# A delta-rule triangle solve on VectorE: two slots per token in place of four experts

### What is the reference?

```python
scores = softmax(h @ Wgate); rw, sel = top_k(scores, 2)      # 4 experts, 2 per token
w_full = zeros(..., E).at[sel].set(rw / sum(rw)); m = w_full > 0
q, k = l2norm(silu(h @ Wq)), l2norm(silu(h @ Wk)); v = silu(h @ Wv)   # 8 heads of 64
beta_e = beta * m; g_e = where(m, g, 0)                      # per expert
def step(S, x):                                              # scan over 31 tokens
    S = S * exp(gt)
    delta = (vt - einsum('bhk,ebhkv->ebhv', kt, S)) * bt
    S = S + kt * delta
    return S, einsum('bhk,ebhkv->ebhv', qt * scale, S)
core = einsum('ble,eblhv->blhv', w_full, o)                  # then norm, gate, Wo
```

### What does the change do?

A token has chosen two experts, so each column (token t) becomes two slots. A triangle is now "row s by two slots of each later token", 29 tokens wide on VectorE (58 columns); the last two tokens (four columns) of both heads are GpSimd's. Masks say whether a row's token holds the expert of a column's slot; decays are not multiplied into the scores beforehand but applied step by step while the rows are eliminated, in seven blocks of four (the last: five) rows. Heads go in pairs, each instruction of one head followed by the same for the other. The TensorE decay products and the 64 large exponentials go; small exponentials of logs (made by GpSimd, summed by VectorE) come. Scores of a pair come back from DRAM together.

```diff
-BESIDE_HEAD2 = (("head2", 2), ("sumA", S), ("sumC", S), ("upper", S), ("lower", 225), ("one", 1))
+BLOCKS = [(25, 4), (21, 4), (17, 4), (13, 4), (9, 4), (5, 4), (0, 5)]
+UPPER = 4
+ROWS = 29
+def steps_to(c, b):                    # instructions of one head
+    return 177 * c + 26 * min(b, 6) + 21 * (b > 6)
...
 # VectorE
-            def solve(n):      # two multiplies and two subtractions for each r, in PSUM and arena
...
+            def solve(c):
...
+                for b, (a, n) in enumerate(BLOCKS):
+                    w = 2 * (ROWS - a)
...
+                    for r in range(a + n - 1, a - 1, -1):
+                        mask = ar(M0 + MASK_AT[b] + (r - a) * w, (1, w))
+                        for hh in range(2):
+                            after(hh)
+                            done(hh, stt(col(hh, r), col(hh, r), bk[:, c % 2, hh, r:r + 1], mask, ALU.mult, ALU.mult))
+                        for s in range(r - 1, a - 1, -1):
+                            for hh in range(2):
...
+                                done(hh, stt(col(hh, s), col(hh, r), arena[:, k0:k0 + 1], col(hh, s), ALU.mult, ALU.add))
+                        if r > a:
+                            for hh in range(2):
...
+                                done(hh, tt(x, x, ar(ST0 + STEP_AT[-1] * hh + STEP_AT[b] + (r - a - 1) * w, (0, r - a), (1, w)), ALU.mult))
+                    if a:
...
+                            done(hh, tt(past[hh], col(hh, a, n), ar(PA0 + PAST_AT[-1] * hh + PAST_AT[b], (w, n), (1, w)), ALU.mult))
...
+                        done(hh, tt(ps(S * hh, (w, n), (1, w)), col(hh, a, n),
+                                    grid(weigh, 8 * T, 4 * T * (c % 2) + 2 * T * hh + 2 * a, (0, n), (1, w)), ALU.mult))
...
+                            done(hh, tt(col(hh, 0, a), col(hh, 0, a), ps(2 * S + 240 * hh + n * w, (0, a), (1, w)), ALU.mult))
...
+                    if a:
+                        for k in range(n - 1, -1, -1):
+                            for hh in range(2):
...
+                                done(hh, tt(ps(S * hh, (w, a), (1, w)), ps(2 * S + 240 * hh + k * w, (0, a), (1, w)),
+                                            key(hh, a + k, (1, a), (0, w)), ALU.mult))
+                            for hh in range(2):
...
+                                done(hh, tt(col(hh, 0, a), col(hh, 0, a), ps(S * hh, (w, a), (1, w)), ALU.add))
...
 # GpSimd
-                for r in range(T - 1, 0, -1):      # one expert: m x r, a multiply and a subtraction
...
+                for r in range(T - 1, -1, -1):     # two tokens of both heads: 8 columns
+                    v = ar(G30 + 8 * r, (1, 8))
+                    link(tt(v, v, ar(W30 + 8 * r, (1, 8)), ALU.mult))
...
+                    link(tt(ar(P30, (8, r), (4, 2), (1, 4)), ar(G30 + 8 * r, (0, r), (4, 2), (1, 4)),
+                            ar(KK0[c % 2] + 32 * r, (1, r), (992, 2), (0, 4)), ALU.mult))
+                    link(tt(below, below, ar(P30, (8, r), (1, 8)), ALU.add))
+                    link(tt(below, below, ar(D30[c % 2] + 8 * r, (0, r), (1, 8)), ALU.mult))
...
 # TensorE
-                for table, e in DECAYS:
-                    mm(psum[:, bank(), :], LGT[:, e, :], late_(table), start=True, stop=True).then_inc(bank_filled, 1)
```

### What did one profiled run look like?

How to read it: one execution, slowest core, us unless ns; L and a number is a source line. 1 busy time by engine, 2 the same in 40 slices (tenths; PEclk the granted TensorE clock), 3 DMA queues, 4 the chain that set the end, 5 groups by cost and what they waited for, 6 DMA issues and landing times.

```text
span 665.7 us, 14638 instructions
## 1 busy us (share of the span) xinstructions
PE 488.1 (73%) x5848; PEld 331.3 (50%) x5848; DVE 540.7 (81%) x1413; ACT 328.1 (49%) x572; POOL 393.9 (59%) x601
## 2 busy tenths in 40 slices
PE   5896592898749978799574599764099877089668
PEld 3765471855325745557331287332059533068438
DVE  5967657163499994499999999999999999999343
ACT  5233526694457645475646226755133676115370
POOL 2643005200088688028896988898988889988000
PEclk9889585697679995699686699776589977589688
DMA  9500000000800073421701001000100000000003
GB/s 190 174 1 0 1 0 1 1 2 14 179 0 0 4 128 127 85 47 66 129 2 63 1 0 49 17 1 1 64 1 0 2 1 2 0 1 0 3 2 122
DMA packets 41284, 24.73 MB, mean 37 GB/s; under 512 B 33664, under 2 KB 39168, under 8 KB 40192
## 3 DMA queue, kind: packets, MB, share of 16 engines
q1 hardware_dynamic: 41216, 23.80, 14.7%
HBM read 13.37 MB, written 10.42 MB: 36 GB/s over the span
## 4 chain that ended last, share of the span: by engine, by line
DVE 47%; PE 30%; ACT 8%; POOL 7%; issue 3%; DMA 1%; SPq 1%; DVEq 0%; POOLq 0%; ACTq 0%
DVE psum L1286 9%; DVE arena L1281 8%; PE psum L518 7%; DVE arena L1274 6%; DVE psum L1283 6%; PE psum L571 4%; PE psum L530 4%; PE psum L536 3%; POOL arena L954 2%; POOL arena L952 2%; PE psum L626 2%; DVE psum L1255 2%; PE psum L393 2%; PE psum L508 2%; DVE arena L1325 1%
## 5 line engine op out<-in xcount | busy, mean ns | idle before, releaser
L954 POOL TENSOR_TENSOR arena<-arena 128x30 f32<-128x30 f32 (+14 forms) x240 | 127.6, 532 | 18.8
L952 POOL TENSOR_TENSOR arena<-arena 128x30 f32<-128x30 f32 (+14 forms) x240 | 117.1, 488 | 18.3
L1286 DVE TENSOR_TENSOR psum<-psum,arena 128x336 f32<-128x336 f32 (+27 forms) x232 | 110.4, 476 | 0.0
L1281 DVE TENSOR_TENSOR arena<-psum,arena 128x336 f32<-128x336 f32 (+27 forms) x232 | 108.6, 468 | 0.0
L1283 DVE TENSOR_TENSOR psum<-psum,arena 128x162 f32<-128x162 f32 (+13 forms) x240 | 88.2, 367 | 0.3
L1274 DVE TENSOR_TENSOR arena<-psum,arena 128x162 f32<-128x162 f32 (+13 forms) x240 | 86.2, 359 | 1.7
L571 PE MATMUL psum<-keep,arena 128*128 128x512 f32 x128 | 75.0, 752 | 16.0 <-ACT arena L814 16.0
L937 POOL TENSOR_TENSOR arena<-arena 128x512 f32<-128x512 f32 x16 | 30.4, 1902 | 94.6 <-ACT arena L823 78.4
L518 PE MATMUL psum<-hnT,keep 128*128 128x512 f32 x128 | 63.3, 643 | 4.6 <-ACT s L779 4.6
L626 PEld LDWEIGHTS psum<-keep,gbuf 128*128 128x128 f32 x248 | 58.3, 310 | 14.9 <-DVE gbuf L1346 6.0
L626 PE MATMUL psum<-keep,gbuf 128*128 128x128 f32 x248 | 56.0, 376 | 5.1 <-DVE gbuf L1346 5.1
(11 more groups left out here) (218 smaller groups left out, 1012.1 us busy)
## 6 DMA issues: line engine op xcount, KB each, us to landing
scratch<-s SPq DMA_DIRECT2D x32, 256.0 KB, 5.3
arena<-scratch SPq DMA_DIRECT2D x7, 1024.0 KB, 4.8
keep<-in_late_dram SPq DMA_DIRECT2D x1, 2309.0 KB, 9.8
arena<-in_xT_dram SPq DMA_DIRECT2D x3, 672.0 KB
out_dram<-h SPq DMA_DIRECT2D x7, 256.0 KB, 2.0
arena<-in_early_dram SPq DMA_DIRECT2D x1, 896.0 KB, 4.7
arena<-in_xT_dram SPq DMA_DIRECT2D x1, 588.0 KB
out_dram<-h SPq DMA_DIRECT2D x1, 192.0 KB, 1.9
```

The costliest lines, as they stand in the source:

```text
L952: tt(p, ar(C30 + 32 * r + r + 1, (0, r), (1, m)), ar(A30 + r + 1, (32, r), (0, m)), ALU.mult).then_inc(mul3, 1)
L954: tt(o, o, p, ALU.subtract).then_inc(sub3, 1)
L1281: tt(plow, column, ar(a0 + fold(0, r), (S, 3), (32, cut), (0, m)), ALU.mult).then_inc(low_mul, 1)
L1286: tt(low, low, plow, ALU.subtract).then_inc(low_sub, 1)
```

### What were the times without the change?

| | before |
|---|---|
| time, median of 3 | 666.71 us |
| profiled execution, time / span | 667.49 / 665.7 us |
| VectorE busy | 540.7 us (81%), 1413 instructions |
| GpSimd busy | 393.9 us (59%) |
| TensorE / ScalarE busy | 488.1 / 328.1 us |
| chain that ended last | VectorE 47%, TensorE 30%, ScalarE 8%, GpSimd 7% |
| VectorE busy, 350 to 600 us, per 50 us | 49.7, 49.6, 49.6, 49.6, 49.6 |
| the four back-substitution lines on VectorE | 110.4 + 108.6 + 88.2 + 86.2 us, 944 instructions |
| first make of a head starts / last transpose starts | 178.10 / 618.98 us |

### What happened to the run time?

Run time went up by 6.3%.

The changed kernel takes 707.76 us (median of 4, 705.38 to 711.05) against 666.78 us: ratio 1.0628, 95% interval 1.0576 to 1.0679. It is 41 us slower.

The account below looks back on a forecast made before the run. VectorE was taken to bound the kernel from first elimination to last transpose. Start 178, eight heads 356 + 72, waits 10 and last stage 45 gave about 660 us, lowered to 655 us, range 605 to 700.

Parts of the forecast that it names:

- start of the solve 178: Begin of VectorE's elimination: some 5 us earlier than 182.9 us, as no decay products precede it; 178 us.
- instructions without contention 356: VectorE's solve, GpSimd's interference left out: 44 us a head, 356 us for eight heads in place of about 433.
- contention 72: GpSimd delaying VectorE's new short all-SBUF instructions, 110 a head: 0.08 us on each, 9 us a head, 72 us.
- waits 10: New waits where a pair of heads starts, for scores from DRAM and keys made by GpSimd: some 10 us.
- last stage 45: The kernel's last stage, which hangs on the end of VectorE's last transpose: about 45 us.
- The rule of 1.04 ns an element plus 0.067 us: VectorE's cost per instruction, read from starts 0.44 us apart at 357 elements and 0.16 us at 87.
- short dependent instructions: Extra time for short dependent VectorE instructions in the new solve: about 1.5 us a head.
- The sums, norms and transposes: VectorE's sums, norms, coefficients and the transpose in the new solve: 5.5 us a head.
- I put the likeliest case a little lower, since GpSimd also yields: Whole kernel: GpSimd gives way to VectorE too, so 655 us in place of the sum of about 660 us.
- The other side: VectorE's all-SBUF instructions each pay 0.13 us beside GpSimd, giving about 700 us; slower had a chance of 0.38.
- the case shown: VectorE instructions of 124 elements in the kernel before: 0.28 us with GpSimd idle, 587 ns on average later.
- The rival: VectorE's elimination: the number of short, mutually dependent instructions costs, 177 a head against 118; no chance given.

### Why was the prediction wrong?

The forecast was 655 us, faster; the kernel takes 707.8 us, slower by 6.3%.

**Main cause.** The new solve does its elimination in 776 short VectorE instructions whose tensor inputs all lie in SBUF, and these wait, inside their own duration, for GpSimd's instructions, which run beside them most of the time (293 of the 440 us from 178 to 618). With GpSimd's elimination and gates made one element wide and VectorE's program untouched, the changed kernel took 615.5 us in place of 707.8: 92 us. The same done to the kernel before gave 15 us (665.7 to 650.7), because its four long back-substitution lines have an operand in PSUM: the costliest took 110.4 us of busy time with GpSimd's work wide and narrow alike. The difference, 77 us, is larger than the whole slowdown of 42 us between these runs; without it the change would have gained 35 us. Moving only the rows of a block (four or five rows that are eliminated together) to PSUM, with GpSimd at full work, brought 655.4 us, 1.4% faster than before.

The Trainium skill states this rule in "SBUF — State Buffer", section "Who interferes with whom": a VectorE instruction with two SBUF inputs contends with a GpSimd instruction that reads SBUF, as its second input comes through the shared read interface. The same page, in "Summary: rules for kernel authors", says that the one that issues second is blocked until the first has finished. The traces agree: eight VectorE instructions that take 1.5 us together when GpSimd is idle took 5.8 us beside four of its 512-element multiplies, which start 1.24 us apart, and the line of 110.4 us with a PSUM operand took the same beside wide and narrow GpSimd work.

**The sum, term by term.** The terms, measured, are set beside the prediction's. It added: start of the solve 178, instructions without contention 356, contention 72, waits 10, last stage 45, and lowered the result of 661 to 655.

- Start 178.4 us, waits inside the solve 11 us (the longest, for ScalarE's norms, 10.8), last stage 45.2 us: right.
- Work without contention, 356 us: right in total, but by two errors that cancel, which is luck. The solve lasts 483 us; 115 us of it is the excess of VectorE's instructions over the shortest of their line and shape, 11 us are waits, and 357 us are left. The rule of 1.04 ns an element plus 0.067 us holds for a tensor_tensor (0.12 us for 48 elements, 0.117 reckoned) and not for scalar_tensor_tensor with a per-partition scalar, whose starts lie 0.18 us apart; that is 32 to 36 us for 600 of them, where 12 us were allowed for short dependent instructions. With constants for the scalars they fell to 0.12 us, so it is the scalar and not the dependence. The sums, norms and transposes were put at 44 us and are some 25 (37 us from start to start, less 13 of excess).
- Contention, 72 us: this is the step that failed, a term whose mechanism was named and whose size was guessed. Each of the 880 all-SBUF instructions counted was put at 0.08 us, although the rows at hand showed 0.3 us for one of 124 elements. On the 776 of the elimination it is 0.105 us by the run with narrow GpSimd work (81.5 us less busy time) and 0.117 us by the run with rows in PSUM (91 us). The whole term is 115 us by the excess in the trace: 100 on the 880, 0.11 us each, 10 on the sums of logs, which the count left out, and 5 in small pieces.
- "I put the likeliest case a little lower, since GpSimd also yields": no row stood behind it, and the 6 us taken off were wrong. GpSimd's gate multiplies took 1,267 ns in the changed kernel and 1,277 before, and its whole busy time was 337.3 us, against 333.3 with the block's rows in PSUM: at most 4 us of yielding.
- The other side was described as it came: 0.13 us on each all-SBUF instruction, about 700 us. A slower kernel had a chance of 0.38 and should have been the forecast, since the case shown (a mean of 587 ns against 0.28 us) lay above it. So did, or nearly, the instructions of the kernel before that are closest in size to the new ones, with 31 elements (groups of VectorE by line, 150 to 660 us, of the kernel before):

```profile
L1225 DVE TENSOR_SCALAR nin<-arena 128x31 f32<-128x31 f32 x8 | 2.7, 338 | 0.0
L1224 DVE TENSOR_SCALAR nin<-arena 128x31 f32<-128x31 f32 x8 | 2.4, 296 | 2.7 <-DMA arena<-scratch 2.7
L1237 DVE SCALAR_TENSOR_TENSOR lc<-nin,lb 128x31 f32<-128x31 f32 x8 | 2.3, 288 | 16.1 <-ACT nin L795 16.1
```

Their means are 0.11 to 0.15 us above the 180 to 190 ns that each took at 168 us, while GpSimd was idle. Applied to 880 instructions that is 97 to 132 us, and those 880 paid 100.

The rival, that more and shorter dependent instructions ate the gain, is not the cause: with 56 instructions more and rows in PSUM the kernel was 52 us faster than the changed one. The short scalar_tensor_tensor did cost up to 0.06 us more than reckoned, but through the per-partition scalar.

No run separates how much of the 92 us is due to GpSimd's elimination and how much to its gates; both were narrowed in one run. The trace of the changed kernel gives an estimate: of the 115 us, 45 lie in VectorE instructions that ran mostly beside a gate multiply, 52 beside the elimination, and some 15 beside the making of logs and keys, which stayed wide in the narrow run, where 24 us of excess were left.

### What carries over to other kernels?

Before moving work from PSUM to SBUF on VectorE, count the instructions whose tensor inputs are then all in SBUF, and look up what GpSimd does beside them; keeping one input in PSUM was worth 52 us here, copies paid. Take the price of contention from rows of the same kind of instruction when GpSimd is busy and when it is idle, and do not discount it: such time is counted as busy and no list of waits shows it. A comparison of one shape's durations beside a busy and beside an idle GpSimd does.

### What did the runs show of the hardware that was not expected?

- A per-partition scalar in scalar_tensor_tensor costs 0.05 to 0.06 us an instruction over a constant: mean durations of 261 and 249 ns against 202 and 201 ns on the two lines.
- The waiting is not only a matter of instructions with two SBUF inputs: a tensor_scalar with one tensor input and a constant (L1240 of the kernel before, 124 elements) took 446 ns on average, 216 ns with GpSimd's work narrow. The Trainium skill, in "SBUF — State Buffer", section "Who interferes with whom", counts tensor_scalar among the operations that can take the port pair that VectorE shares with GpSimd, where its operands allow a two-port mode; this agrees.
- Contention can grow on what is left: with the block's rows in PSUM, two lines of multiplies that still read SBUF alone grew from means of 332 and 338 to 472 and 519 ns. Why they grew is not shown.
